# Seven zero products on TensorE between the two halves of the second pair's expert weights

### Which function is being tuned?

```python
def _L0_ffn_ref(inputs, gamma, beta, w_q, keys, key_in, key_out):   # h=8, nk=32, kd=128, k=8
    xn = (x - mu) * rsqrt(var + BN_EPS) * gamma + beta
    q = (xn @ w_q.T).reshape(b, n, 2, h, kd).transpose(2, 0, 1, 3, 4)
    sim = einsum('pbnhd,hkpd->pbnhk', q, keys)
    s, i = top_k(sim, k)
    ...
    scores, pk = top_k(all_scores, k)
    idx = take_along_axis(all_idx, pk, axis=-1)
    o = einsum('bnd,bnhkd->bnhk', inputs, key_in[idx])
    o = gelu(o) * softmax(scores, axis=-1)
    return einsum('bnhk,bnhkd->bnd', o, key_out[idx])
x = layernorm(x + attn(x)); x = layernorm(x + xattn(x, ctx)); x = layernorm(x + ffn(x))
```

### What does the change do?

On TensorE, after the first half of the second pair's weights, seven products of 512 zero columns are put into the queue, behind a wait for the emptying of the first pair's weights (the zero products write bank 1, which held some of these).

```diff
@@ -1354,6 +1354,8 @@
             results(0, 0)
             pe.wait_ge(s2["sim_ok"], 4)
             weights(1, 0)
+            pe.wait_ge(s2["wsb_ok"], 2)
+            keep_busy(*[512] * 7)
             weights(1, 1)
             for p, h in RESULTS[1:]:
                 if p == 0:
```

### Where does the old version spend its time?

How to read it: one execution, slowest core, us unless ns; L and a number is a source line. 1 busy time by engine, 2 the same in 40 slices (tenths; PEclk the granted TensorE clock), 3 DMA queues, 4 the chain that set the end, 5 groups by cost and what they waited for, 6 DMA issues and landing times.

```text
span 394.4 us, 13165 instructions; the slowest of 8 cores (390.1 to 394.4 us)
## 1 busy us (share of the span) xinstructions
PE 324.0 (82%) x4687; PEld 200.9 (51%) x4687; DVE 336.4 (85%) x1123; ACT 266.4 (68%) x761; POOL 206.4 (52%) x593
## 2 busy tenths in 40 slices
PE   8699999999999999999999999999968560034574
PEld 3444555555555555555555555557646430033574
DVE  5168798999999999999999999997356589999895
ACT  3334799899998999899989999888652451003320
POOL 1111154667678768777777867867555310280221
PEclk9699999999999999999999999999988895555658
DMA  2974775468568776654456445510000300000001
GB/s 66 188 135 105 102 120 108 101 105 132 102 100 111 124 111 91 123 123 111 88 117 130 105 95 97 95 33 5 3 2 0 106 1 1 0 4 5 0 3 29
DMA packets 91816, 30.36 MB, mean 77 GB/s; under 512 B 76008, under 2 KB 91368, under 8 KB 91624
## 3 DMA queue, kind: packets, MB, share of 16 engines
q1 hardware_dynamic: 91608, 29.45, 41.0%
q10 hardware_dynamic: 144, 0.07, 0.1%
HBM read 11.94 MB, written 0.26 MB: 31 GB/s over the span
## 4 chain that ended last, share of the span: by engine, by line
PE 30%; POOL 24%; DVE 17%; issue 13%; ACT 11%; DMA 2%; SPq 1%; POOLq 1%; DVEq 0%; ACTq 0%
PE psum L1162 6%; PE psum L1212 6%; ACT p L613 5%; ACT qk_parts L559 3%; PE psum L1085 3%; POOL rstd L500 3%; DVE topi L933 3%; PE psum L1243 3%; POOL rstd L476 2%; DMA bias_t<-in_L_attn_b_proj 2%; PE psum L1218 2%; DVE nmax L806 2%; PE psum L1274 2%; DVE top L924 2%; POOL qk_parts L482 2%
## 5 line engine op out<-in xcount | busy, mean ns | idle before, releaser
L806 DVE TENSOR_REDUCE nmax<-psum 128x4 f32<-128x512 f32 x256 | 171.7, 676 | 13.4 <-PE psum L1212 12.1
L613 ACT ACTIVATE p<-psum 128x512 f32<-128x512 f32 x256 | 148.3, 614 | 20.5 <-PE psum L1218 18.6
L1212 PE MATMUL psum<-k,q 32*128 32x128 bf16 x1024 | 89.0, 215 | 3.7 <-ACT p L613 1.6
L1218 PE MATMUL psum<-q,k 32*128 32x128 bf16 x1024 | 90.3, 216 | 0.6 <-ACT p L613 0.5
L1212 PEld LDWEIGHTS psum<-k,q 32*128 32x128 bf16 x1024 | 55.4, 92 | 63.0 <-DVE nmax L806 43.1
L1162 PE MATMUL psum<-p,vp 128*32 128x256 f32 x1024 | 68.7, 385 | 0.2 <-ACT p L613 0.2
L1218 PEld LDWEIGHTS psum<-q,k 32*128 32x128 bf16 x1024 | 56.1, 92 | 3.4 <-ACT p L613 2.0
L482 POOL TENSOR_TENSOR qk_parts<-qk_rest,qk_parts 128x128 bf16<-128x128 f32 x32 | 14.6, 456 | 64.7 <-ACT qk_parts L559 64.4
L559 ACT ACTIVATE qk_parts<-psum 128x384 bf16<-128x384 f32 x64 | 27.9, 489 | 19.7 <-PE psum L1243 16.9
L1162 PEld LDWEIGHTS psum<-p,vp 128*32 128x32 f32 x1024 | 26.6, 109 | 18.2 <-ACT p L613 0.7
L1243 PE MATMUL psum<-w_qkv,xT_all 128*128 128x384 f32 x64 | 27.5, 512 | 0.0
(11 more groups left out here) (179 smaller groups left out, 726.2 us busy)
## 6 DMA issues: line engine op xcount, KB each, us to landing
xT_all<-in_xT SPq DMA_DIRECT2D x8, 256.0 KB, 3.7
x_all<-in_x SPq DMA_DIRECT2D x8, 256.0 KB, 3.2
cT_all<-in_ctxT SPq DMA_DIRECT2D x8, 240.0 KB, 3.4
c_all<-in_ctx SPq DMA_DIRECT2D x8, 240.0 KB, 3.8
wq_s<-in_L_ffn_w_q SPq DMA_DIRECT2D x16, 64.0 KB, 2.2
iota_t<-const_iota SPq DMA_DIRECT2D x1, 1024.0 KB, 5.9
gel<-in_L_ffn_key_in SPq DMA_DIRECT2D x4, 128.0 KB, 7.4
k<-qk_parts SPq DMA_TRANSPOSE x32, 3.3
```

The source lines that it names most:

```text
L613: nc.scalar.activation(p32[:, k, :], st_bank[k % 2][:, :], ACT.Exp, scale=SCALE).then_inc(s1["exp_ok"], 1)
L806: nc.vector.tensor_reduce(nmax[b % 2][:, MC * k:MC * k + MC], s_bank[k % 2][:, :].rearrange("q (g k) -> q g k", g=MC), AX.X, ALU.max, nega ...
L1212: last_s = mm(s_bank[at % 2][:, cols], q4[scored % DEEP][rows, slot, :], k4[scored % DEEP][rows, slot, :], start=True, stop=True)
L1218: last_st = mm(st_bank[k % 2][:, cols], k4[b % DEEP][rows, slot, :], q4[b % DEEP][rows, slot, :], start=True, stop=True)
```

### What were the times without the change?

| | us |
|---|---|
| device time, median of 3 runs | 397.12 (396.35 to 397.37) |
| the profiled execution, its own time | 396.53 |
| its span on the slowest core (core 7) | 394.4 |
| spans of the eight cores | 390.1 to 394.4 |
| TensorE matmul busy | 324.0 (82%) |
| VectorE busy | 336.4 (85%) |
| ScalarE busy | 266.4 (68%) |
| GpSimd busy | 206.4 (52%) |

### Faster or slower?

The edit hardly moved the run time (-0.33%).

The changed kernel took 395.93 us (median of 20 runs) beside 397.10 us (median of 20 runs of the kernel before). The ratio is 0.9967 with a 95% interval of 0.9952 to 0.9982, so some 1.3 us were gained; it leaves out the slow runs, in which one die had a lower clock and took longer, and the medians do not.

What follows compares the result with a forecast made beforehand. VectorE's operand building was taken to set TensorE's gap, and VectorE's later product the results' start. Gains of 0.7 us before the results and 0.9 us in them sum to 1.6 us less: 395.6 us, range 394.9 to 396.9 us.

Steps and rivals of the forecast that it cites:

- The results at the higher clock: TensorE's results, after the second half's products, take 5.3 us in place of 6.2, another 0.9 us gained.
- When the clock rises: On TensorE, the clock rises after 3.3 us of dense work counted from 376.4 us, so at 379.7 us.
- The delay and the second half's products: Seven zero products take 2.9 us, delaying the second half 0.3 us; its products end near 381.6 us, not 382.7.
- The bound by VectorE: Results can't start before VectorE's product of 380.41 us ends at 381.94 us; gives back 0.3 us, leaves 0.7.
- That nothing worse can happen than a late rise: Strongest opposing case: clock doesn't rise before 384.5 us, leaving only the 0.3 us delay, 397.4 us; slower had chance 0.04.

### Why was the prediction right, and which of its steps was off?

The gain has one main cause: with the gap on TensorE between the products of the two halves filled, the granted clock was back at 1.00 (2.4 GHz) when the last three of the four groups of results (the products with key_out, which end TensorE's work) began, and they took 5.3 us instead of 6.3. Before, it came back 1.8 us into them.

**That the products and not the wait act.** With the added wait alone and no zero products the kernel took 397.32 us beside 397.38 us, and the clock came back as late as before. This is shown.

**The results at the higher clock.** It was predicted that they would take 5.3 us instead of 6.2. In the stretch from 384.50 to 389.80 us, all of it at 1.00, TensorE was busy with them for 5.29 us, and between their start on TensorE and VectorE's reading of the last of them the time fell from 388.97 - 382.69 = 6.28 us to 389.83 - 384.51 = 5.32 us. That is 0.96 us of the 1.35 us that were saved on core 7 between the start of VectorE's last operand product of the first half (blo) and the end of the last normalization (the tail, 20.10 us before and 18.75 us after). This step was right, and it is the larger part.

**When the clock rises.** It was predicted that it would rise 3.3 us after the first zero product, when the second half's products (the 128 small ones behind the zero products) had just begun. This is the step that failed. On core 7 it rose at 383.2 us, 4.6 us after the first zero product, with 59 of that half's 128 products already done at 0.50; on four of the eight cores it rose like that, 6.8 us after its fall, and on the other four 3.4 us after it, under the zero products (on core 5, 1.6 us after the first of them). The 3.3 us came from a single earlier rise and were taken for a fixed delay. The trace of before already spoke against that: there TensorE worked without a pause from 379.09 us, first on the small products of the second half and then on the results, and the clock came back only at 384.5 us, 5.4 us later. That even the late rises came ahead of the results, by 1.1 us or more, was in part luck, as no step of the prediction had worked out so late a rise. The Trainium skill (page "TensorE: Matmul & The Clock Gate", Part 1) says that the window in which activity is judged is free-running, "it doesn't reset when your kernel starts", so that the point of transition varies from run to run, by 500 ns either way. The trace agrees that the point varies, but not on how much: the rises came 5.6 to 9.1 us after the same event (the start of blo) on eight cores that run the same instructions, so they lie up to 3.4 us apart, and that measurement decides here.

**The delay and the second half's products.** A delay of 0.3 us was predicted, then 2.3 us for these products. The zero products took 3.10 us instead of 2.9 and delayed them by 0.42 us, and they took 2.79 us, half of it at the low clock. So the results began 0.39 us earlier on core 7, not 0.7; this is the term that was sized too large. With the 0.96 us above it makes 1.35 us on core 7; 1.6 us had been summed up (397.12 us less 1.6 is 395.5, not the 395.6 us that was written). The device time fell by some 1.3 us.

**The bound by VectorE.** It was predicted that the results can't start before VectorE's product of gelu values has ended, so that a better clock ahead of that is worth no more. This held, and it is why it mattered so little which of the two rises a core had. Where the clock rose early, the second half's products took 2.3 us, and TensorE then waited 0.77 us for that product; the tail was 18.73 us, beside 18.75 us with the late rise. With seven more zero products ahead of the first half's products one core had the clock at 1.00 throughout the tail, which was 18.74 us. So 18.7 us is what the clock can give here.

**That nothing worse can happen than a late rise.** The strongest way to a longer time was said to be that the clock doesn't come back, with 0.3 us of delay. There is a worse one: the clock rises early and falls again about when the results begin, so that they run at the lower clock. In the profiled execution this happened on core 6, where the tail was 20.28 us, longer than before. With seven products ahead of each half the clock fell shortly before the results on seven of eight cores, with tails of up to 21.54 us, and the kernel took 398.51 us beside 397.38 us, 0.29% slower than before. In the change it was seldom: one core of the sixteen in its two traces. What decides it on a given core is not settled: of the four cores with the early rise in the first trace, core 6 had the latest one (6.5 us after the start of blo), and the clock fell 3.4 us after it; but with three products between the halves it rose at 5.6 and 5.7 us on two cores and fell again 3.4 us later on both.

**Place and amount.** With the same seven products only ahead of the first half the kernel took 397.78 us beside 397.38 us (ratio 1.0006), as the clock held where nobody waits for TensorE and fell in the next gap. With three products between the halves it took 398.34 us beside 397.38 us (ratio 1.0014); both intervals hold 1. So in these runs the gain needed the gap between the halves filled, and three products did not fill it. Numbers between three and seven, and above seven, were not tried.

### What carries over to other kernels?

Ask of a filler not whether it raises the clock but whether the clock is high while the products run that set the end, and whether another engine gates them anyway. Expect a change of clock to come at different times on different cores, and look at all of them: where a filler brought it back earlier here, it sometimes fell again about when the results began. When stages ahead vary by more than the gain, compare traces from a common event onward.

### What did the runs show of the hardware?

The clock fell though TensorE was never idle for long. Before the change it fell at 374.3 us on core 7, after an idle time of 2.2 us and 0.9 us of the small products (128x32). Timeline of TensorE on core 7, before:

```profile
373.36 0.21 PE L1324 MATMUL psum<-bhi,xhot 128*64 128x32 f16 x2 [2.22 <-DVE blo L1003]
```

On core 6 of the change it rose at 376.2 us and fell again at 379.6 us. In the 3.4 us between lie a pause of 0.31 us, the 128 small products, and the greater part of a pause of 0.79 us (timeline of core 6: the start of the small products, and that of the results):

```profile
376.82 0.21 PE L1324 MATMUL psum<-bhi,xhot 128*64 128x32 f16 x2 [0.31 <-DVE blo L1003]
...
379.85 7.00 PE L1338 MATMUL psum<-kout,wsb 128*64 128x128 f32 x96 [0.79 <-DVE wsb L1030]
```

The Trainium skill ("TensorE: Matmul & The Clock Gate", section "Why this matters for your kernels") names long idle gaps of TensorE between bursts of matmuls as what brings the lower clock. In these traces gaps of 0.31 and 0.79 us with the small products beside them went with a fall as well. Whether it is the small products that count for less was not tested.

The tails of seven cores in one execution of the change, and that of the one core with its clock at 1.00 throughout, agree within 0.04 us (18.72 to 18.76 us), while the clocks of the seven rose at times up to 3.4 us apart.
